# A two-layer graph kernel on one core: the leaky slope moved into ScalarE's logit pass, and the batch loop written out

**Trace summary.** How to read it: one execution, slowest core, us unless ns; L and a number is a source line. 1 busy time by engine, 2 the same in 40 slices (tenths; PEclk the granted TensorE clock), 3 DMA queues, 4 the chain that set the end, 5 groups by cost and what they waited for, 6 DMA issues and landing times.

```text
span 1638.4 us, 26697 instructions
## 1 busy us (share of the span) xinstructions
PE 1424.5 (87%) x8888; PEld 1222.5 (75%) x8888; DVE 1342.7 (82%) x2670; ACT 1099.5 (67%) x1902; POOL 673.4 (41%) x556
## 2 busy tenths in 40 slices
PE   3788989989898998989899898989989898998674
PEld 2677777878787787877778787777878787787564
DVE  7677898897979889797988979888897988888533
ACT  5667767676676767667677766767776676776331
POOL 1334454443434444343544434354443435444311
PEclk9889999999999999999999999999999999999877
DMA  5000000000000000000000000000000000000000
GB/s 173 1 14 2 13 14 14 26 13 26 13 13 13 13 26 13 23 15 13 13 13 26 13 17 22 13 13 13 26 13 16 23 13 13 1 27 1 26 22 17
DMA packets 30104, 31.70 MB, mean 19 GB/s; under 512 B 1265, under 2 KB 28913, under 8 KB 30065
## 3 DMA queue, kind: packets, MB, share of 16 engines
q1 hardware_dynamic: 30064, 31.20, 5.9%
HBM read 22.81 MB, written 8.39 MB: 19 GB/s over the span
## 4 chain that ended last, share of the span: by engine, by line
PE 33%; DVE 30%; issue 21%; POOL 6%; ACT 4%; DVEq 1%; POOLq 0%; ACTq 0%
DVE score L988 6%; DVE score L992 5%; POOL score L1273 5%; PE ps_gen L330 4%; PE ps_gen L332 4%; PE ps_gen L331 4%; PE ps_gen L512 4%; DVE probT L937 4%; PE ps_z L330 3%; PE ps_turn L369 3%; PE ps_z L332 3%; PE ps_z L331 3%; DVE value L937 2%; DVE y L1084 2%; DVE bn L942 2%
## 5 line engine op out<-in xcount | busy, mean ns | idle before, releaser
L1273 POOL TENSOR_SCALAR score<-score,rinv 128x512 f32<-128x512 f32 x320 | 318.4, 1012 | 282.1 <-DVE rinv L1003 282.1
L988 DVE SCALAR_TENSOR_TENSOR score<-score 128x512 f32<-128x512 f32 x320 | 309.4, 1006 | 4.5 <-ACT score L693 3.7
L659 ACT ACTIVATE probT<-ps_turn 128x512 fp32r<-128x512 f32 x320 | 188.1, 593 | 173.1 <-PE ps_turn L369 122.5
L369 PE MATMUL ps_turn<-ident,score 128*128 128x128 f32 x1280 | 192.7, 286 | 105.7 <-POOL score L1273 88.5
L369 PEld LDWEIGHTS ps_turn<-ident,score 128*128 128x128 f32 x1280 | 157.4, 147 | 143.2 <-POOL score L1273 49.7
L992 DVE CUSTOM_DVE_ANT_0 score<-score,mask 128x512 f32<-128x512 f32 x320 | 260.4, 848 | 0.0
L1286 POOL TENSOR_TENSOR zT<-elu,zT 128x1024 fp32r<-128x1024 f32 x64 | 159.7, 2495 | 234.8 <-ACT zT L659 234.8
L937 DVE TENSOR_TENSOR probT<-ps_turn,probT 128x512 fp32r<-128x512 f32 x320 | 217.7, 684 | 43.7 <-ACT probT L659 40.4
L712 ACT ACTIVATE score<-score,negmax 128x512 f32<-128x512 f32 x320 | 227.2, 715 | 20.9 <-DVE negmax L996 20.9
L330 PE MATMUL ps_z<-probT,value 128*128 128x512 f32 x512 | 216.8, 423 | 12.3 <-DVE elu L1018 9.7
L332 PE MATMUL ps_z<-probT,value 128*128 128x512 f32 x512 | 203.2, 397 | 0.0
(11 more groups left out here) (144 smaller groups left out, 3497.2 us busy)
## 6 DMA issues: line engine op xcount, KB each, us to landing
xin<-in_x SPq DMA_DIRECT2D x16, 512.0 KB, 3.5
xres<-in_x SPq DMA_DIRECT2D x16, 512.0 KB, 3.5
out<-h1f SPq DMA_DIRECT2D x16, 512.0 KB, 2.9
score<-in_L_gnn_W_heads SPq DMA_DIRECT2D x2, 512.0 KB, 5.7
score<-in_adj SPq DMA_DIRECT2D x1, 1024.0 KB, 10.9
score<-in_L_gnn_W_out SPq DMA_DIRECT2D x1, 1024.0 KB, 13.4
elu<-in_L_gnn_a_heads SPq DMA_DIRECT2D x1, 512.0 KB, 7.6
h1f<-in_L_gnn_a_heads SPq DMA_DIRECT2D x1, 512.0 KB, 8.7
```

Source lines behind the costliest of these rows:

```text
L369: last = nc.tensor.transpose(ps_turn[:, c % 2, i * P:(i + 1) * P], p[:, i, c * P:(c + 1) * P], ident[:, :])
L659: return nc.scalar.activation(dst, src, ACT.Copy)
L988: stt(out=tile[:, i, :], in0=tile[:, i, :], scalar=SLOPE, in1=tile[:, i, :], op0=ALU.mult, op1=ALU.max).then_inc(leaky_ready, 1)
L1273: nc.gpsimd.tensor_scalar(p, p, rinv[:, s, i:i + 1], 1.0, ALU.mult, ALU.mult).then_inc(probs_ready, 1)
```

**Starting point.**

- time, median of 3 (lowest, highest): 1640.32 us (1639.52, 1644.75)
- span of the profiled execution: 1638.4 us
- TensorE matmul, busy: 1424.5 us, 87% of the span
- VectorE, busy: 1342.7 us, 82%
- ScalarE, busy: 1099.5 us, 67%
- GpSimd, busy: 673.4 us, 41%
- from 480 to 580 us: TensorE, VectorE, ScalarE busy: 91.9, 86.8, 69.8 us
- granted TensorE clock from 480 to 580 us: 0.98
- first and last broadcast of an output head (L469): 143.3 and 1543.1 us, 15 steps apart
- table loads on ScalarE: 1, of 1.28 us
- chain that ended last: TensorE 33%, VectorE 30%, issue 21%, GpSimd 6%, ScalarE 4%

**Computes.**

```python
e = f1[:, :, :, None] + f2[:, :, None, :]
e = jnp.where(e > 0, e, LEAKY_ALPHA * e)          # LEAKY_ALPHA = 0.01
e = jnp.where(adj[None, None] > 0, e, NEG_INF)
attn = jax.nn.softmax(e, axis=-1)
return jnp.einsum('bhnm,bhmo->bhno', attn, Wh)
```

**Change tried.** ScalarE's pass over the logits becomes a Prelu with the slope as its alpha, in place of an Identity. VectorE's slope pass and its semaphore are taken out; the masked maximum runs in place on the score tiles as before, and now waits for ScalarE's tile. Every step is written out; no engine has a loop.

```diff
         def steps(eng, step, drain=None):
-        for t in range(FIRST_STEP, LOOP_FROM):
-            step(t)
-        with eng.Fori(LOOP_FROM, B - 2) as t:
-            step(t)
-        for t in range(B - 2, B):
+        for t in range(FIRST_STEP, B):
             step(t)
         for t in range(B, B + 2):
             (drain or step)(t)
...
-                    nc.scalar.activation(score[SCORE_BUFFER[s]][:, i, :], bcast, ACT.Identity, bias=bias)\
+                    nc.scalar.activation(score[SCORE_BUFFER[s]][:, i, :], bcast, ACT.Prelu, bias=bias, alpha=SLOPE)\
                         .then_inc(logits_ready, 1)
...
                 for i in tiles:
                     dve.wait_ge(logits_ready, 4 * (n - 1) + i + 1)
-                    stt(out=tile[:, i, :], in0=tile[:, i, :], scalar=SLOPE, in1=tile[:, i, :], op0=ALU.mult,
-                        op1=ALU.max).then_inc(leaky_ready, 1)
-                for i in tiles:
-                    wait_apart(dve, leaky_ready, 4 * (n - 1) + i + 1, ident_ready)
                     ttr(out=tile[:, i, :], in0=tile[:, i, :], in1=mask[:, i, :], scale=1.0, scalar=LOWEST,
                         op0=ALU.add, op1=ALU.max, accum_out=rowmax[:, s, i:i + 1]).then_inc(masked_ready, 1)
```

More of the change, by code:

```diff
@@ L118, in wait_apart @@
     def wait_apart(eng, sem, value, reached):
-        if not isinstance(value, int):
-            eng.compute_val(value)
         eng.wait_ge(reached, 1)
@@ L238, in build @@
         bcast_ready = sem("bcast_ready")
-        logits_ready, leaky_ready, masked_ready = sem("logits_ready"), sem("leaky_ready"), sem("masked_ready")
+        logits_ready, masked_ready = sem("logits_ready"), sem("masked_ready")
         negmax_ready, exp_done, rinv_ready, probs_ready = (
```

**Forecast.** The prediction took TensorE to set the pace, its waits being the gain: 4.5 us of waits and 0.5 of clock a step, 5 x 15.5 = 78 us, plus a few at start and drain, giving 1560 us, between 1525 and 1605.

**After the run.** Change in run time: -8.4%.

The changed kernel takes 1502.55 us (median of 4 runs, 1496.63 to 1507.0) against 1641.07 us before (1639.52 to 1644.75): a ratio of 0.9162, 95% interval 0.9146 to 0.9178. The profiled execution of the changed kernel spans 1494.7 us, that of before 1638.4 us; it is the shortest of the four runs. Lines have moved: L693 is now L661, L992 is L956, L1273 is L1237, L369 is L337.

The account below looks back on a forecast made before the run.

Parts of the forecast that it names:

- That TensorE sets the pace and the gain is its waits: Steady steps: TensorE is busy 91.9 of 100 us; the change can win the remaining 8%, some 7.5 us a step.
- 4.5 of the 6.6 us of waits a step: TensorE's waits ending on VectorE's work or GpSimd's normalising total 6.6 us a step; some 4.5 expected to go.
- those four waits: TensorE's waits on VectorE or GpSimd's normalising: 28.7 + 10.3 + 9.8 + 7.9 = 56.7 us in about 8.6 steps.
- the place that I had looked at: TensorE's largest wait, 3.6 us: two slope passes (3.48 us) and their masks precede the row inverses; GpSimd idles 2.04 us.
- the 2 to 3 us: GpSimd's normalising, behind the row inverses, was to start 2 to 3 us sooner without the slope passes.
- the 309 us: VectorE work removed: 320 slope passes of 1006 ns, 309 us, about 19 us a step.
- 0.5 us a step for the clock: TensorE's clock, granted at 0.98: about 0.5 us a step of the time lost in a reduced clock would go.
- A few us for the start and the drain: At the kernel's start and drain, where one unit's chain lies bare, a few us more would be gained.
- Written-out steps would change nothing large: Writing out the loop's steps should change nothing large; no size was given.
- The way to the other side: ScalarE reloads tables alternating Prelu and Exp: 12 loads of 1.28 us, 15 us a step, about 1700 us; slower 0.07.

**Why the forecast had the way right and the size wrong.**

**The main cause.** The 320 slope passes on VectorE lay on the way to TensorE's next work: VectorE came later to what TensorE awaited, and GpSimd normalised more slowly beside them. With the passes taken out and the loop kept, the kernel takes 1506.1 us; with the steps written out alone it takes 1637.4 us, where the whole change takes 1502.6 and the kernel before 1641.1. So nearly all of the 138.5 us is the missing pass.

**The sum.** The forecast was 1560 us: 4.5 us of waits and 0.5 us of clock in each of 15.5 steps, 78 us in all, and a few for the start and the drain. The kernel came out 57 us below that, under the range of 1525 to 1605 us. All three terms were too small. Between the two profiled executions 143.7 us went: 91 us are idle time of TensorE in the steps (forecast: 70), 35 us are its busy time there (forecast, as clock: 8), and 17 us are start and drain.

**That TensorE sets the pace and the gain is its waits: right as far as it went.** It idled 7.75 us of a step of 93.32 us and now idles 1.66 us of 84.87. The forecast left a second part, the busy time, almost at nothing.

**4.5 of the 6.6 us of waits a step: this term was too small.** Of those four waits 5.5 us went (56.7 us of a stretch of 800 us before, 10.9 after), and 0.6 us more with a wait for another GpSimd pass (L1286) that the forecast had not counted. All of TensorE's idle time fell by 6.1 us a step. I weighed the slope pass as something that makes normalising late by 2 to 3 us at one place and took the other waits as going only in part. They went entirely: the waits for the copy of the values, for the exponential-linear step and for the split of the transposed scores are off the list of TensorE's waits. In both units tried, the pass stood ahead of a different thing that TensorE awaited: put back for the unit behind whose masks a row inverse stands, the pass costs 37 us by a wait of 3.4 us for normalising; put back for another unit it costs 30 us by a wait of 1.5 us for the values. At the place that I had looked at, the 2 to 3 us were wrong too, and the wait of 3.58 us fell by 2.4 for two reasons. The row inverse comes only 1.2 us sooner without the pass, and GpSimd's normalising takes 3.57 us and not 4.52, which I had missed.

**Two engines on SBUF.** How long GpSimd takes to normalise four tiles depends on the masks and slope passes that VectorE runs over SBUF beside it: in the timelines it took 2.71 us with neither, 3.57 with two masks, 4.52 with two slope passes and two masks, 6.60 with four slope passes and four masks. This is why changing the order alone in the kernel before (the row inverse moved ahead of the passes) gave 1646.7 us and no gain: GpSimd started 2.09 us sooner and took 2.08 us longer. A worse order does cost: with the row inverse moved behind all masks in the changed kernel, VectorE's work the same, it took 1525.3 us. And it is why 54 of the 309 us came back as longer masks: between 480 and 1280 us 28 masks take 2.4 us or more, where 9 did before. One of them takes 2.89 us instead of 0.68: it starts 0.05 us after a GpSimd addition of 2.38 us and ends 0.56 us behind its end. The Trainium skill, page "SBUF — State Buffer", section "Who interferes with whom", states that a VectorE instruction with two SBUF inputs contends with a GpSimd instruction that reads SBUF, and that the order of issue decides which of the two is blocked. The 2.89 us and the 2.71 to 6.60 us agree with it.

**0.5 us a step for the clock: too small.** TensorE's busy time of a step fell by 2.36 us, with as many matmuls as before. In the kernel before, the granted clock was 0.5 (1.2 GHz, the lower of its two levels) in the microseconds from 716 to 718, behind the wait of 3.58 us, and 0.83 over the ten from 712 to 722, which is some 1.7 us lost in that step. In the changed kernel it is 1.00 over the stretch from 480 to 1280 us. I had read the mean of 0.98 as a small matter, although 0.02 x 93.3 us is already 1.9. What the other 0.7 us of busy time are is not shown, and the clock was not tried by itself.

**A few us for the start and the drain: too small.** The first output head's broadcast starts at 130.4 us instead of 143.3, and 4.0 us went behind the last one. Part of that is again the clock, 0.83 from 100 to 130 us before and 1.00 after, some 5 us. It is partly luck: the profile after is of the shortest of four executions. With the slope passes out and the loop kept, the clock over those 30 us was 0.84 and the broadcast started at 137.9 us.

**Written-out steps would change nothing large: right**; alone they gave 3 to 4 us.

**The way to the other side, table loads at each turn from slope to exponential: it did not come.** There is one table load in the trace after, as before, and the pass takes 693 ns either way. The Trainium skill, page "ScalarE activation tables: per-element evaluation and per-set limits", section "What a function is on this engine", says that an instruction with the same operands costs the same whichever table is read; these rows agree.

**What to carry to other kernels.**

A pass on an engine with idle time can still be worth all of its neighbours' waits: look for what stands behind it in that engine's order, and count every place, not the longest wait alone. Where VectorE and GpSimd both work over SBUF, a pass taken from one may shorten the other as well (4.52 to 3.57 us here), and reordering them may only move the time from one to the other. A mean clock of 0.98 in a kernel that TensorE bounds is some 2% of its time, and a change that shortens the waits may give it back too.

**What the runs showed of the hardware that I had not expected.**

The granted clock doesn't follow from the length of the last wait. Behind a wait of 3.58 us in the kernel before, with waits of 0.88 and 0.67 us in the 17 us ahead of it, it was 0.5. With the slope pass back for one unit, in the execution profiled, waits of 3.37 us and one of 3.60 us left it at 1.00, and those shorter waits were not on its list of TensorE's waits. With the row inverse behind the masks TensorE waited 1.84 us at the same place in each of ten steps: behind six of these waits the clock fell to 0.5, as from 658 to 660 us, and behind four it stayed at 1.00. So the same wait went either way, and what else decides it stays open.
